# A two-layer graph kernel on eight cores: eight row chunks instead of ten in the similarity stage, an earlier flag load, and two spreads written as transposes

**Profiler page.** The page is one execution under the profiler, slowest core; times in us unless marked ns, Lnnn a source line. Parts: engine busy times, 40 slices in busy tenths (PEclk is TensorE's granted clock), DMA queues, the critical chain, the costliest instruction groups (busy, mean ns, idle before and its releaser), DMA issues.

```text
span 293.9 us, 4126 instructions; the slowest of 8 cores (284.6 to 293.9 us)
## 1 busy us (share of the span) xinstructions
PE 277.3 (94%) x1502; PEld 237.2 (81%) x1502; DVE 218.6 (74%) x368; ACT 158.3 (54%) x261; POOL 83.8 (28%) x87
## 2 busy tenths in 40 slices
PE   8899998959999999999999979998999999999991
PEld 3799888748898889889888979886888988887870
DVE  0546789899899999798799944139897275687984
ACT  3658576594666363458389714003566133737764
POOL 4000009625181940598205590000000020121310
PEclk9989889998999999988999985799999999999997
DMA  6999993487693004220000000004000000000033
GB/s 148 299 283 284 265 342 118 128 192 220 166 334 94 0 3 141 59 88 0 0 4 0 0 4 0 0 0 112 33 1 0 2 0 0 3 0 0 2 144 143
DMA packets 10246, 26.56 MB, mean 90 GB/s; under 512 B 1392, under 2 KB 1520, under 8 KB 10224
## 3 DMA queue, kind: packets, MB, share of 16 engines
q1 hardware_dynamic: 10224, 26.29, 30.2%
HBM read 24.18 MB, written 2.10 MB: 89 GB/s over the span
## 4 chain that ended last, share of the span: by engine, by line
PE 79%; DVE 10%; issue 5%; DMA 3%; ACT 1%; DVEq 0%; ACTq 0%; SPq 0%
PE bank L662 18%; PE bank L669 9%; PE bank L1282 8%; PE bank L1280 8%; PE bank L1281 8%; PE bank L823 5%; PE bank L617 3%; DMA raw_l<-in_L_gnn_W_lang 3%; PE bank L681 3%; PE bank L813 2%; PE bank L666 2%; PE bank L782 2%; DVE xn L563 2%; PE bank L640 2%; DVE stats L1606 2%
## 5 line engine op out<-in xcount | busy, mean ns | idle before, releaser
L662 PE MATMUL bank<-xn_lo,xn_hi 128*128 128x512 f32 x240 | 92.6, 415 | 3.6 <-DVE xn_lo L569 3.6
L669 PE MATMUL bank<-xn_hi 128*128 128x256 f32 x240 | 69.1, 288 | 0.0
L662 PEld LDWEIGHTS bank<-xn_lo,xn_hi 128*128 128x128 f32 x240 | 47.6, 198 | 12.1 <-DVE xn_lo L569 4.6
L446 ACT ACTIVATE xn_hi<-xn 128x1024 fp32r<-128x1024 f32 x30 | 31.6, 1062 | 38.7 <-PE bank L669 31.7
L493 POOL TENSOR_TENSOR sq<-sq 128x512 f32<-128x512 f32 x20 | 32.1, 1634 | 65.5 <-ACT sq L422 56.6
L669 PEld LDWEIGHTS bank<-xn_hi 128*128 128x128 f32 x240 | 47.7, 199 | 2.6
L563 DVE TENSOR_TENSOR xn<-x_ring,bank 128x1024 f32<-128x1024 f32 x32 | 37.6, 1212 | 10.0 <-PE bank L648 10.0
L569 DVE TENSOR_TENSOR xn_lo<-xn,xn_hi 128x1024 fp32r<-128x1024 f32 x30 | 41.7, 1425 | 0.9 <-ACT xn_hi L446 0.9
L422 ACT ACTIVATE sq<-x_ring 128x2048 f32<-128x2048 f32 (+1 forms) x17 | 30.8, 1810 | 9.5 <-DMA x_ring<-in_x 8.2
L1558 POOL TENSOR_TENSOR on_diag_g<-raw_o,ident 128x512 f32<-128x512 f32 x1 | 1.8, 1793 | 59.4 <-ACT raw_o L1438 59.4
L666 PE MATMUL bank<-xn_hi 128*128 128x256 f32 x60 | 17.2, 287 | 0.0
(11 more groups left out here) (256 smaller groups left out, 661.2 us busy)
## 6 DMA issues: line engine op xcount, KB each, us to landing
x_ring<-in_x SPq DMA_DIRECT2D x32, 512.0 KB, 11.1
x_sb<-in_x_own SPq DMA_DIRECT2D x8, 256.0 KB, 7.0
out<-raw_o SPq DMA_DIRECT2D x8, 256.0 KB, 2.1
raw_l<-in_L_gnn_W_lang SPq DMA_DIRECT2D x4, 256.0 KB, 9.2
raw_v<-in_L_gnn_W_V SPq DMA_DIRECT2D x1, 1024.0 KB, 8.6
raw_o<-in_L_gnn_W_O SPq DMA_DIRECT2D x1, 1024.0 KB, 10.9
raw_g<-in_L_gnn_W_grav SPq DMA_DIRECT2D x1, 1024.0 KB, 5.1
x_next<-in_x_own SPq DMA_DIRECT2D x4, 256.0 KB, 3.6
```

Of the source, the lines that this page charges most:

```text
L446: nc.scalar.activation(xn_hi[:, s, :, :], xn[:, s, :, :], ACT.Copy).then_inc(hi_ready, 1)
L662: nc.tensor.matmul(banks[t][:], left, xn_lo[:, s, j, :], start=first and (t > 0 or DIRECT == 0), stop=last_row and t > 0, skip_group_check ...
L669: return nc.tensor.matmul(hh(banks, t).rearrange("p (m n) -> p m n", n=P), left, blocks[:, a:b + 1:b - a, :], start=False, stop=last_row, ...
```

**Old kernel.**

| | before |
|---|---|
| median of the timed runs | 294.04 us |
| the profiled execution | 295.88 us, span 293.9 us |
| spans of its cores | 284.6 to 293.9 us |
| mean granted TensorE clock of its cores | 0.935 to 0.987 of full speed |
| busy, share of the span | PE 94%, DVE 74%, ACT 54%, POOL 28% |

**Task.**

```python
def _ada_gcn(xn, weight, bias):                      # layer 0; xn is x as (N=512, B=64, L=128)
    x_norm = xn / jnp.maximum(jnp.linalg.norm(xn, axis=-1, keepdims=True), 1e-12)
    mean_sim = jnp.einsum('nbl,mbl->nm', x_norm, x_norm) / B
    k = max(int(N * 0.3), 1)
    ...                                              # keep the k largest of each row, the node itself excluded
    A = jnp.where(mask, mean_sim, 0)
    deg = A.sum(axis=0)
    dinv = jnp.where(deg > 0, jax.lax.rsqrt(deg), 0)
    An = dinv[:, None] * A * dinv[None, :]
    xw = jnp.einsum('nbl,lo->nbo', xn, weight)
    return jnp.einsum('sd,sbl->dbl', An, xw) + bias

def _L1_gnn_ref(h, causal_mask, W_lang, W_grav, W_V, W_O, gate_logit, log_sigma):
    z_l, z_g, v = h @ W_lang.T, h @ W_grav.T, h @ W_V.T
    zn = z_l / jnp.maximum(norm(z_l), EPS)
    A_l = jnp.maximum(zn @ zn.T, 0.0) * not_eye
    sq = jnp.sum(z_g * z_g, axis=-1, keepdims=True)
    d2 = jnp.maximum(sq + sq.T - 2.0 * z_g @ z_g.T, 0.0)
    A_g = jnp.exp(-d2 / (2.0 * sigma * sigma)) * not_eye
    K = w_l * row_stochastic(A_l * causal_mask) + (1.0 - w_l) * row_stochastic(A_g * causal_mask)
    return (K @ v) @ W_O.T
```

**Patch.** The 64 rows are cut into chunks of 2, 2, 4, 4, 4, 16, 16, 16 instead of 2, 2, 4 and seven times 8; one unit instead of two goes to TensorE in plain fp32; the orders of all engines in this stage are new. The load of the flag sum and its branch stand ahead of VectorE's wait for the kept rows, and the flags' matmul one product earlier. Each spread is four transposes of a broadcast column instead of one product of a constant matrix with a diagonal one; `d_norm` and its VectorE instruction are gone, and one small multiplication (`twice`) is new.

```diff
-CHUNKS = [2, 2, 4] + [8] * 7
+CHUNKS = [2, 2, 4, 4, 4, 16, 16, 16]
-DIRECT = 2
+DIRECT = 1
-SIM_TENSOR = ("warm20 reduce0 reduce1 ml0 expand0 ml1 ml2 expand1 reduce2 ml3 expand2 gram0 gram1 reduce3 gram2 "
-              "expand3 gram3 gram4 reduce4 gram5 gram6 expand4 reduce5 gram7 expand5 gram8 gram9 reduce6 gram10 "
...
+SIM_TENSOR = ("warm20 reduce0 reduce1 ml0 expand0 ml1 ml2 ml3 expand1 reduce2 gram0 expand2 reduce3 gram1 reduce4 "
+              "expand3 gram2 expand4 gram3 gram4 gram5 reduce5 expand5 gram6 gram7 gram8 gram9 gram10 gram11 gram12 "
+              "reduce6 gram13 expand6 gram14 gram15 gram16 gram17 gram18 gram19 reduce7 gram20 expand7 gram21 "
+              "gram22 gram23 gram24 gram25 gram26 gram27 gram28 gram29")
...
+SIM_VECTOR = ("one1 wlow0 wlow1 invert0 scale0 wlow2 wlow3 invert1 two2 scale1 invert2 two3 lo1 one3 scale2 scale3 "
+              "two4 one4 invert3 lo2 invert4 lo3 scale4 scale5 scale6 scale7 lo4 add5.2 lo5 add5.3 two5 one5 lo6 "
+              "invert5 lo7 scale8 scale9 lo8 lo9 scale10 scale11 scale12 scale13 lo10 scale14 lo11 add6.2 lo12 "
+              "add6.3 two6 one6 lo13 scale15 invert6 lo14 lo15 scale16 scale17 scale18 lo16 scale19 lo17 add7.2 "
+              "lo18 lo19 add7.3 scale20 two7 one7 lo20 scale21 scale22 invert7 lo21 scale23 lo22 scale24 scale25 "
...
+SIM_POOL = ("row5.1.0 row5.1.1 row5.1.2 row5.1.3 row6.1.0 row6.1.1 row6.1.2 row6.1.3 row7.1.0 row7.1.1 row7.1.2 "
+            "row7.1.3 vl0 vl1 gl0 gl1 vl2 vl3 mls0 gl2 mls1 mls2 gl3 mls3")
...
-                "product11 flags product12 product13 degrees0 degrees1 degrees2 degrees3 product14 product15 "
+                "flags product11 product12 product13 degrees0 degrees1 degrees2 degrees3 product14 product15 "
...
         def branch():
             dve.wait_ge(bad_known, 1)
-            dve.wait_ge(kept, NT)
             with dve.If(dve.value_load(c["any_bad"][0:1, 0:1], min_val=0, max_val=P * 44) > 0):
                 select_slowly()
 
+            dve.wait_ge(kept, NT)
             nc.vector.memset(c["decided"][:], 0.0).then_inc(graph_ready, 1)
...
             def spread_squares(g, _):
 
-                pe.wait_ge(diag_g_ready, g + 1)
+                pe.wait_ge(sq_g_ready, g * 3 + 2)
                 pe.wait_ge(g_ready, g * PAIRS + PAIRS)
-                nc.tensor.matmul(own_bank(g, 0)[:], c["twos"][:], flat(on_diag[g]["g"]), start=True, stop=True
-                                 ).then_inc(spread_g_done, 1)
+                for b in range(GROUP):
+                    last = nc.tensor.transpose(own_bank(g, 0)[:, tile_cols(b)],
+                                               twice[g][:, b:b + 1].to_broadcast([P, P]), c["ident"][:])
+                last.then_inc(spread_g_done, 1)
...
-                nc.tensor.matmul(own_bank(g, 1)[:], c["ones"][:], flat(d_norm), start=True, stop=True
-                                 ).then_inc(spread_l_done, 1)
+                for b in range(GROUP):
+                    last = nc.tensor.transpose(own_bank(g, 1)[:, tile_cols(b)],
+                                               norm[g][:, 2, b:b + 1].to_broadcast([P, P]), c["ident"][:])
+                last.then_inc(spread_l_done, 1)
```

More of the change, by code:

```diff
@@ L38 @@
 SQ_SLOTS, PAIR_SLOTS = 5, 4
-DIRECT = 2
+DIRECT = 1
 TAIL_PAIRS = 2
-SIM_TENSOR = ("warm20 reduce0 reduce1 ml0 expand0 ml1 ml2 expand1 reduce2 ml3 expand2 gram0 gram1 reduce3 gram2 "
[3 rows of a table removed]
-SIM_SCALAR = ("square0 square1 wl0 root0 wl1 widen0 wl2 root1 wl3 widen1 square2 square3.0 root2 widen2 mlhi0 mlhi1 "
[5 rows of a table removed]
-SIM_VECTOR = ("one1 invert0 wlow0 wlow1 invert1 wlow2 wlow3 scale0 two2 scale1 invert2 scale2 scale3 add3.1 two3 "
[6 rows of a table removed]
+SIM_TENSOR = ("warm20 reduce0 reduce1 ml0 expand0 ml1 ml2 ml3 expand1 reduce2 gram0 expand2 reduce3 gram1 reduce4 "
[3 rows of a table added]
+SIM_SCALAR = ("square0 square1 wl0 wl1 root0 widen0 wl2 wl3 root1 square2 widen1 mlhi0 mlhi1 mlhi2 mlhi3 square3 "
[5 rows of a table added]
+SIM_VECTOR = ("one1 wlow0 wlow1 invert0 scale0 wlow2 wlow3 invert1 two2 scale1 invert2 two3 lo1 one3 scale2 scale3 "
[6 rows of a table added]
 SUMMED_BY_TENSOR = (0, 2)
[L63 to L66, removed]
+SIM_POOL = ("row5.1.0 row5.1.1 row5.1.2 row5.1.3 row6.1.0 row6.1.1 row6.1.2 row6.1.3 row7.1.0 row7.1.1 row7.1.2 "
+            "row7.1.3 vl0 vl1 gl0 gl1 vl2 vl3 mls0 gl2 mls1 mls2 gl3 mls3")
 AIM = TOPK - 4
@@ L164, in put @@
         assert small["at"] <= x_ring, name
-    for name in ("ident", "ones", "twos", "adj", "mask"):
+    for name in ("ident", "ones", "adj", "mask"):
         put(name, [P, P])
@@ L193, in buffers @@
         put(f"norm{g}", [P, 3, GROUP])
+        put(f"twice{g}", [P, GROUP])
     at("x_ring", x_ring, [P, RING_ROWS, N])
@@ L248, in buffers @@
     free += FOUR // 2
-    for name in ("on_diag_l0", "on_diag_g0", "on_diag_l1", "on_diag_g1", "d_norm", "k_mat"):
+    for name in ("on_diag_l0", "on_diag_g0", "on_diag_l1", "on_diag_g1", "k_mat"):
         at(name, free, [P, GROUP, P])
@@ L281 @@
 CONSTANTS = 5 + len(set(CHUNKS))
-FILLED = CONSTANTS + 5 + COUNTS
+FILLED = CONSTANTS + 4 + COUNTS
 def make_constants(nc, pool, c, cleared, filled):
@@ L305, in make_constants @@
     nc.gpsimd.tensor_scalar(c["self_b"][:], c["ident"][:], SELF, None, ALU.mult).then_inc(filled, 1)
-    nc.gpsimd.memset(c["twos"][:], 2.0).then_inc(filled, 1)
     nc.gpsimd.iota(c["rank2"][:], pattern=[[2, 8]], base=SIGNS_AT_TOPK, channel_multiplier=0,
@@ L512, in ml_part @@
                                     ALU.subtract).then_inc(ml_split, 1)
[L514 to L518, removed]
         make_constants(nc, pool, c, cleared, filled)
-        run(SIM_POOL, {"low": after_low, "folded": after_one, "row": row, "mls": ml_part, "vl": v_part, "gl": g_part})
+        run(SIM_POOL, {"row": row, "mls": ml_part, "vl": v_part, "gl": g_part})
     @block.vector
@@ L1181, in layers @@
         masked = on_diag
-        d_norm, k_mat, kt_hi, kt_lo = (c[n] for n in ("d_norm", "k_mat", "kt_hi", "kt_lo"))
+        k_mat, kt_hi, kt_lo = (c[n] for n in ("k_mat", "kt_hi", "kt_lo"))
         stats, moments, sd, root_idle = (c[n] for n in ("stats", "moments", "sd", "root_idle"))
         sq = [{m: c[f"sq_{m}{g}"] for m in "lg"} for g in range(GROUPS)]
-        norm = [c[f"norm{g}"] for g in range(GROUPS)]
+        norm, twice = [c[f"norm{g}"] for g in range(GROUPS)], [c[f"twice{g}"] for g in range(GROUPS)]
         row = [{m: c[f"row_{m}{g}"] for m in "lg"} for g in range(GROUPS)]
@@ L1189, in layers @@
         every_mask = c["mask"][:, None, :].to_broadcast([P, GROUP, P])
-        def each(small):
-            return small[:, :, None].to_broadcast([P, GROUP, P])
         def flat(t):
@@ L1230, in layers @@
                                                               sem("sq_l_ready"), sem("sq_g_ready"))
-        guarded, rooted, norm_step, d_ready = sem("guarded"), sem("rooted"), sem("norm_step"), sem("d_ready")
+        guarded, rooted, norm_step = sem("guarded"), sem("rooted"), sem("norm_step")
         spread_g_done, spread_l_done = sem("spread_g_done"), sem("spread_l_done")
@@ L1349, in spread_squares @@
             def spread_squares(g, _):
-                pe.wait_ge(diag_g_ready, g + 1)
+                pe.wait_ge(sq_g_ready, g * 3 + 2)
                 pe.wait_ge(g_ready, g * PAIRS + PAIRS)
-                nc.tensor.matmul(own_bank(g, 0)[:], c["twos"][:], flat(on_diag[g]["g"]), start=True, stop=True
-                                 ).then_inc(spread_g_done, 1)
+                for b in range(GROUP):
+                    last = nc.tensor.transpose(own_bank(g, 0)[:, tile_cols(b)],
+                                               twice[g][:, b:b + 1].to_broadcast([P, P]), c["ident"][:])
+                last.then_inc(spread_g_done, 1)
             def spread_norms(g, _):
-                pe.wait_ge(d_ready, g + 1)
+                pe.wait_ge(norm_step, g * NORM + 2)
                 pe.wait_ge(g_ready, g * PAIRS + PAIRS)
-                nc.tensor.matmul(own_bank(g, 1)[:], c["ones"][:], flat(d_norm), start=True, stop=True
-                                 ).then_inc(spread_l_done, 1)
+                for b in range(GROUP):
+                    last = nc.tensor.transpose(own_bank(g, 1)[:, tile_cols(b)],
+                                               norm[g][:, 2, b:b + 1].to_broadcast([P, P]), c["ident"][:])
+                last.then_inc(spread_l_done, 1)
             def k_transpose(g, _):
@@ L1456, in gauss @@
                 act.wait_ge(kern_g_ready, g + 1)
-                act.wait_ge(sq_g_ready, g * 2 + 2)
+                act.wait_ge(sq_g_ready, g * 3 + 3)
                 for b in range(GROUP):
@@ L1657, in squares_g @@
                 nc.vector.tensor_reduce(sq[g]["g"][:], on_diag[g]["g"][:], AX, ALU.add).then_inc(sq_g_ready, 1)
-                dve.wait_ge(sq_g_ready, g * 2 + 1)
-                nc.vector.tensor_scalar(sq[g]["g"][:], sq[g]["g"][:], scal[:, 2:3], 2.0, ALU.mult, ALU.mult
```

(4 more changed lines are left out.)

**Estimate beforehand.** The prediction took TensorE (94% busy) to bound most of the span, and summed similarity stage, wait, clock and spreads: 294.0 - 2 - 1.5 - 4 - 0.5 = 286.0 us, between 281.0 and 291.0 us.

**After the run.** Run time went down by 2.9%.

The kernel after takes 285.34 us (median of four executions: three at 284.82 to 285.44, one at 308.76) against 293.96 us before: ratio 0.9707, 95% interval 0.9679 to 0.9734.

The account below looks back on a forecast made before the run.

Parts of the forecast that it names:

- an earlier decision: Between the last kept row and `decided`: loading during the four keeps saves 1.5 us of wait and 4 us by clock.
- the similarity stage: Similarity stage: two chunks fewer relieve TensorE, but VectorE gets longer additions; only 2 us net gain counted.
- the spreads: Spreads: four transposes replace each wide fp32 product, saving 0.3 us four times on a full TensorE; 0.5 us taken.
- the clock: Right after TensorE's stand at the decision: without it the clock should stay at 2.4 GHz; 4 us taken.
- the wait: TensorE's 1.7 us stand before `decided`: should nearly vanish if the load starts while the four keeps run; 1.5 us.
- dropped norm products: Similarity stage: two chunks fewer drop two reduces and two expands, about 3.3 us.
- the unit moved out of plain fp32: Similarity stage: one unit moved from plain fp32 to three split passes costs an estimated 0.5 us.
- a VectorE that would eat the rest: Similarity stage: six 128x2048 additions replace two, 9.1 us more on VectorE, against an estimated 5 us saved there.
- The other side: Similarity stage: 16-row chunks delay `lo`, TensorE stands at chunk borders, clock falls; 8 us lost, about 296 us; slower: 0.09.

**Why the prediction was right.**

The prediction gave 286.0 us (281.0 to 291.0); 285.34 was measured. Its larger part was right in kind and size: an earlier decision was to give 5.5 us and gave 5.4 and 6.0 where it was run apart. Of the rest, 2 us for the similarity stage were too few and rested on three readings that failed, and 0.5 us for the spreads did not come. That the total lies within 0.7 us is in part luck.

**Main cause: TensorE's stand before `degrees`, and the clock behind it.** The prediction took 1.5 us for the wait and 4 us for the clock, 5.5 together. With this part undone in the kernel after, the time was 288.70 us in place of 282.74: 6.0 of the 10.2 us that the whole change gave on that chip (292.96 to 282.74 us; two executions of each but the kernel before, which has four). Done alone on the kernel before, it gave 5.4 us on another chip (305.97 to 300.58 us). That the stand itself lowered the clock here was shown by filling it: with eight matmuls of zeros in the wait, and the wait as long as ever, no core fell to 0.50 behind it, and the kernel took 302.57 us against 305.97.

**The wait.** VectorE loaded the flag sum at 169.3 us, after the kept rows; after the change it loads at 163.8 us, while the first of the four keeps runs (163.7). From the branch to `decided` it is 2.9 us both times (170.2 to 173.1, and 164.7 to 167.6); the change did not shorten it, it laid it beside the 2.5 us of keeps. TensorE's stand of 1.7 us was gone, but the flags' matmul, moved ahead of a product, now waits 0.7 us for ScalarE, so the way to `degrees` became only 1.1 us shorter where 1.5 were forecast. The Trainium skill, in "Runtime: NRT & Kernel Launch", Instruction fetch mechanics, says that a taken branch whose target is not among the instructions already fetched waits for them to be fetched by DMA; the 2.9 us with nothing to wait for agree with it, and no run here separated fetching from the rest.

**The clock.** The prediction took 4 us. Before the change, behind a stand of 1.7 us, the granted clock fell to its lower level, 1.2 GHz, on six of eight cores, for 6.8 to 13.7 us (a core loses half of such a stretch); the two others did not fall, though they stood for 1.8 and 2.0 us. After the change none fell, which made the stretch from `degrees` to the last `mix` product 3.5 us shorter on the mean and 6.5 us on the slowest core. Filling the wait gave an estimated 4.3 us by the clock alone: 3.4 us of time, and 0.9 us by which the fillers held `degrees` back. The Trainium skill, in "TensorE: Matmul & The Clock Gate", Part 1, says that TensorE's clock is throttled by default and that activity releases it; the filled wait agrees, with no 0.50 behind it. A busy engine was not always enough: with the norm products of two chunks doubled, the clock fell to 0.50 on seven of eight cores behind 2 us of back-to-back products of 16 columns, without a stand.

**The similarity stage.** The prediction counted 2 us, from 3.3 us of dropped norm products, 0.5 us of extra cost for the unit moved out of plain fp32, and a VectorE that would eat the rest. The stage became 5.1 us shorter on the mean of the cores (145.3 to 140.2), 3.2 us by less busy time of TensorE and 1.9 by less idle time. Taken from the times, the similarity stage and the spreads gave less: 4.2 us on the chip where the decision part was undone (10.2 less 6.0). Three readings failed:

- The plain unit is the dearer one. The prediction put the split unit at 0.5 us more, an estimate without rows. By start to start in the chain of waits, one plain matrix of products takes 0.43 us for two matmul records and 1.73 for eight, so a row takes 2.16 us and a unit of two rows 4.3 us. A row of a split unit at the same clock takes 1.53 us (103.61 to 105.14), a unit 3.1. Moving one unit from plain to split saves TensorE about 1.2 us of work, an estimate from these rows; it does not cost 0.5. It was not run apart. The lines are those of core 2 before, start and us, at granted clock 1.00:

```profile
27.10 0.43 PE bank L678 x2
27.54 1.73 PE bank L681 x8
29.26 0.43 PE bank L678 x2
```

```profile
103.61 0.23 PE bank L662
103.84 0.12 PE bank L666
103.96 0.12 PE bank L669
...
105.14 0.23 PE bank L662
```

- The norm products were priced by summed busy times, and the records of TensorE overlap: that gave 3.3 us for two chunks. By the chain a reduce is 0.79 us and an expand 0.44, 2.5 us for two. Doing these of two chunks twice in the kernel after lengthened the stage by 2.2 us (four cores each; 3.2 against the same four cores of the kernel with the decision part undone). So they lie on the critical path at nearly full price.
- VectorE did not get fuller. Nine microseconds of long additions came, as forecast (4.6 to 13.7 us), but its busy time in the stage fell from about 117 to 112 us. The remainders `xn_lo` went from 1449 to 1268 ns on the mean of the cores and `o_lo` from 1500 to 906, while GpSimd's row additions went from twenty to twelve and its busy time in the stage from 57 to 34 us. The traces show the link: before, 11 of the 30 `xn_lo` of core 5 ran mostly beside GpSimd and took 1748 ns, the others 1238; after, it was 3 of 31. TensorE's waits for `xn_lo` fell from 3.8 to 0.7 us. With twelve additions given back to GpSimd, VectorE was busy 3.9 us longer, and the kernel took 288.01 us in place of 282.74; but `xn_lo` stayed at 1291 ns, since those additions mostly ran beside other instructions, so what the lighter GpSimd gave is not sized. The Trainium skill, in "GPSIMD Engine Reference", 1. Specifications, says that GpSimd shares SBUF interfaces with VectorE, in contention where a VectorE instruction has two SBUF inputs. The trace agrees for `xn_lo` and for `o_lo`, which has two and went from 902 to 1453 ns under that load, and for the scaling, whose second input is a PSUM bank and which stayed at 1213. It does not agree for every such instruction: in the same run a 128x2048 addition of VectorE, which has two as well, ran beside GpSimd from 44.6 us and took 2.28 us as always; there it was GpSimd's addition that took longer, 3.28 us where the mean of the twelve is 2.01.

The orders of all four engines changed too, and no run has the new chunks with the old orders, so what the orders gave is open.

**The spreads.** The prediction took 0.5 us, from 0.3 us of TensorE's work four times. The transposes do relieve TensorE by that much (busy 89.4 to 88.1 us behind the last `mix` product), but its idle time grew by 1.1 us, and the stretch took 96.7 us before and 96.6 after. TensorE now waits 1.1 us for VectorE's `k_mat`, a wait that the kernel before did not have. By this trace VectorE's chain ends last behind the spreads, and what TensorE saved there became waiting; no run put the spreads back alone.

**Why the sum still held.** By the stretches of the profiled executions the parts gave 5.1, 1.1, 3.5 and 0.1 us, together 9.8, against a forecast of 2, 1.5, 4 and 0.5. The medians lie only 8.6 us apart, since the profiled execution of before (295.88 us) lies 1.9 us over its median, so the 5.1 may be somewhat too large. A similarity stage that gave more than forecast stood against a wait, a clock and spreads that on the mean gave 1.3 us less.

The similarity part done alone showed how a faster stage can lose its gain: on the slow-clock chip it reached the stage's end 5.6 us earlier than a kernel with the old stage and the filled wait, but the kernel's end only 1.8 us earlier than the kernel before. There the stretch at 0.81 lay later, from 60 to 224 us in place of 31 to 192, and the part behind `mix` took 2.7 us longer.

**The other side.** The feared delay by the 16-row chunks (a fuller VectorE, stands of TensorE at the chunk borders, 296 us) did not come. TensorE still stands around 50 to 55 us (busy 2.16 of 5 us on core 4) and meets 0.50 behind it, as it did before at 60 to 65 us (1.99 of 5 us on core 5), but from 80 to 120 us it is busy for 40.00 of 40 us, as before.

**What to carry to other kernels.**

Price a stand of TensorE by two terms, its length and half of the low-clock stretch behind it; here 1.7 us of standing cost the slowest core 7.6 us (1.1 and 6.5). Where the stand can't be removed, a few matmuls of zeros in it can save the larger part (here 3.4 of 5.4 us); take no more of them than fit the wait. Price TensorE work by start to start in the chain and never by summed busy times of overlapping records. Before trusting that VectorE is full, ask which of its instructions are slow only because GpSimd runs beside them, and look at single instructions: the mean of a group hides it.

**What the runs showed of the hardware.**

- The low-clock stretches at 0.50 lasted between about 3 and 14 us, and different cores with nearly the same stand (1.7 to 2.0 us) got different lengths, or none.
- The clock fell to 0.50 with TensorE busy throughout, behind 2 us of back-to-back products of 16 columns, on seven of eight cores.
- `xn_lo`, 128x1024 with two SBUF inputs, took 1238 ns where GpSimd was mostly idle and 1748 ns on the mean beside its additions; a single one took 2.32 us.
- On one chip the granted clock was 0.81 for some 160 us of the span on every core, with TensorE full, and returned to 1.00 at about 192 us with TensorE as busy as ahead of it (12.00 of 12 us at a mean of 0.96, then 86.75 of 92 at 0.99). In both kernels with the new similarity stage it began near 60 us rather than 31 and ended near 224: it lasted as long, but lay elsewhere. The stage alone does not set this: on another chip four cores of a kernel with the new stage had 0.81 from about 26 to 186 us. The kernel before took 305.97 us on the first of these chips, 292.96 and 293.96 on two others. The Trainium skill, in "TensorE: Matmul & The Clock Gate", Part 1, gives such a clock, 13/16 of full speed, to a peak-current limit that acts once three cores of a die run dense matmuls and holds while the load lasts. The value agrees; that it holds as long as the load does not, as it ended with TensorE as busy as before.
